# Attention values and denominators: a full-width product per head, or two half-width products that share the array

## The diff under test

Both heads' products of one span are now made together: the weights are 64 columns, V for bank 0 of psV and ones for bank 1, and head h writes partitions 64h to 64h + 63. Bank 0 then holds the values of both heads, bank 1 the denominators of both. The `sel` weights are laid out to match. Each span has four products of 64 weight columns where it had two of 128. Each eviction is one copy of 128 partitions instead of two copies of 64.

```diff
@@ def den(m):  (ScalarE)
-                act.activation(den_[0:DH, cols], psV[DH:P, 0], ACT.Copy)
-                act.activation(den_[DH:P, cols], psV[0:DH, 1], ACT.Copy).then_inc(e["den_made"], 1)
+                act.activation(den_[:, cols], psV[:, 1], ACT.Copy).then_inc(e["den_made"], 1)
@@ def values(F):  (TensorE)
-                for h in range(2):
+                for part in range(2):
                     if f in (0, 3):
                         c = f // 3
-                        pe.matmul(psV[:, h], sel[:, n % 2 * 2 + h], eT[:, 512 * c:512 * (c + 1)], start=True, stop=False,
+                        pe.matmul(psV[:, part], sel[:, n % 2 * 2 + part], eT[:, 512 * c:512 * (c + 1)], start=True, stop=False,
                                   skip_group_check=True)
+                for part in range(2):
                     for j, c, at in FILLS[f]:
                         q, w = span(j, c)
-                        ins = pe.matmul(psV[:, h, q - 512 * c:q - 512 * c + w], V3[:, j, DH * (1 - h):DH * (3 - h)],
-                                        E[:, F % 4, h, at:at + w], start=False, stop=(f + 1 in ENDS), skip_group_check=True)
+                        for h in range(2):
+                            ins = pe.matmul(psV[DH * h:DH * (h + 1), part, q - 512 * c:q - 512 * c + w],
+                                            V3[:, j, DH * (1 - part):DH * (2 - part)], E[:, F % 4, h, at:at + w],
+                                            start=False, stop=(f + 1 in ENDS), skip_group_check=True)
                 ins.then_inc(e["pv_made"], 1)
@@ def null_selectors():  (VectorE, once)
-                    ch.link(dve.scalar_tensor_tensor(out=sel[:, i, at:at + DH], in0=vl[:], scalar=ident[:, 64 + i:65 + i],
+                    ch.link(dve.scalar_tensor_tensor(out=sel[:, i - i % 2, at:at + DH], in0=vl[:], scalar=ident[:, 64 + i:65 + i],
                                                      in1=selt[:], op0=ALU.mult, op1=ALU.add))
-                    ins = dve.tensor_copy(sel[:, i, DH - at:2 * DH - at], sel1[:, i:i + 1].to_broadcast([P, DH]))
+                    ins = dve.tensor_copy(sel[:, i - i % 2 + 1, at:at + DH], sel1[:, i:i + 1].to_broadcast([P, DH]))
@@ def ev(n, c):  (VectorE)
-                for h in range(2):
-                    rows = slice(DH * h, DH * (h + 1))
-                    ins = dve.tensor_copy(AO[rows, n % 8, 512 * c:512 * (c + 1)], psV[rows, h])
-                ins.then_inc(e["ev_made"], 1)
+                dve.tensor_copy(AO[:, n % 8, 512 * c:512 * (c + 1)], psV[:, 0]).then_inc(e["ev_made"], 1)
```

## What the kernel has to compute

```python
# x: (4, 1024, 512); 16 heads of 64; one k and one v head
xn = ln(x, g_norm)
q = l2norm(xn @ Wq) * q_scale            # (b, 16, n, 64)
k, v = split(xn @ Wkv)                   # (b, n, 64) each; the null row is put in front
k = l2norm(k) * k_scale
sim = einsum('bhid,bjd->bhij', q, k) * 8 + attn_bias      # causal
attn = softmax(sim)
out = einsum('bhij,bjd->bhid', attn, v)
x = x + ln(out @ Wout, g_out)
x = x + moe(x)                           # 8 experts, top 2, and a shared expert
```

## Where the time went without the edit

| | |
|---|---|
| median of 3 runs | 2259.43 us (2255.22 to 2259.95) |
| the profiled execution | 2258.9 us, span 2257.2 us |
| TensorE busy | 2107.2 us (93%), 10478 matmul records |
| weight loads busy | 1446.9 us (64%) |
| VectorE busy | 1351.0 us (60%) |
| ScalarE busy | 903.0 us (40%) |
| mean granted clock of TensorE | 0.973 |
| attention's value products | 158.6 to 1428.3 us of the span |

### Profiler output for the unedited kernel

How to read it: one execution, slowest core, us unless ns; L and a number is a source line. 1 busy time by engine, 2 the same in 40 slices (tenths; PEclk the granted TensorE clock), 3 DMA queues, 4 the chain that set the end, 5 groups by cost and what they waited for, 6 DMA issues and landing times. The chain is left out here.

```text
span 2257.2 us, 30909 instructions
## 1 busy us (share of the span) xinstructions
PE 2107.2 (93%) x10478; PEld 1446.9 (64%) x10479; DVE 1351.0 (60%) x2691; ACT 903.0 (40%) x1483; POOL 155.5 (7%) x201
## 2 busy tenths in 40 slices
PE   4679999999999999999999999939999999999998
PEld 2466666786666786666786665737864444444786
DVE  7757778757778757778767776673322222222576
ACT  3335555435555435555435555311112222222211
POOL 0000000000000000000000000024420000000354
PEclk9779999999999999999999999969999999999999
DMA  5152011133011133111123110146842222222576
GB/s 167 58 181 76 19 57 57 66 112 111 21 57 56 66 106 94 44 57 57 57 93 118 43 38 19 56 161 230 283 169 88 93 91 85 93 93 89 182 231 196
DMA packets 139071, 224.14 MB, mean 99 GB/s; under 512 B 19136, under 2 KB 68928, under 8 KB 136912
## 3 DMA queue, kind: packets, MB, share of 16 engines
q1 hardware_dynamic: 127600, 188.03, 25.8%
q0 software_dynamic: 10240, 33.56, 4.5%
q10 hardware_dynamic: 1120, 1.08, 0.1%
HBM read 142.87 MB, written 79.77 MB: 99 GB/s over the span
## 5 line engine op out<-in xcount | busy, mean ns | idle before, releaser
L788 PE MATMUL psV<-E,V 128*128 128x512 f32 (+3 forms) x1536 | 554.7, 495 | 0.0
L1133 DVE TENSOR_TENSOR E<-E,EB 128x1024 f32<-128x1024 f32 (+3 forms) x384 | 355.2, 954 | 110.9 <-ACT E L506 108.5
L506 ACT ACTIVATE E<-psS,negc 128x1024 f32<-128x1024 f32 (+1 forms) x320 | 323.6, 1022 | 193.5 <-PE psS L764 191.8
L788 PEld LDWEIGHTS psV<-E,V 128*128 128x128 f32 x1536 | 265.0, 190 | 181.4 <-issue 133.2
L1969 DVE TENSOR_TENSOR m_lh<-m_G,m_lh 128x256 f32<-128x256 f32 (+1 forms) x104 | 52.7, 507 | 359.1 <-ACT m_lh L1764 359.1
L1845 PE MATMUL m_G<-m_wgu,m_late 128*128 x576 | 259.1, 592 | 0.0
L764 PE MATMUL psS<-QT,KT 64*128 64x512 f32 (+3 forms) x2304 | 255.3, 358 | 1.1 <-ACT E L506 0.9
L764 PEld LDWEIGHTS psS<-QT,KT 64*128 64x128 f32 x2304 | 185.0, 187 | 64.3 <-issue 30.8
L1764 ACT ACTIVATE m_lh<-m_G 128x256 f32<-128x256 f32 (+1 forms) x104 | 46.7, 449 | 394.3 <-PE m_G L1845 216.5
L811 PE MATMUL psQ<-Wst,xnTh 128*128 128x256 f32 x896 | 187.9, 308 | 6.0 <-issue 5.2
L1845 PEld LDWEIGHTS m_G<-m_wgu,m_late 128*128 128x128 f32 x576 | 103.8, 190 | 103.3 <-issue 103.3
(11 more groups left out here) (310 smaller groups left out, 3433.2 us busy)
## 6 DMA issues: line engine op xcount, KB each, us to landing
EB<-bias_rows SPq DMA_DIRECT2D x32, 1024.0 KB, 6.1
sorted_rows<-zero SPq DMA_DIRECT2D x4, 4608.0 KB, 22.5
m_xq<-sorted_rows SPq DMA_DIRECT2D x72, 256.0 KB, 2.7
expert_rows<-m_yo SPq DMA_DIRECT2D x72, 256.0 KB, 2.0
Wst<-wq_parts SPq DMA_DIRECT2D x16, 1024.0 KB, 8.3
xtok<-in_x SPq DMA_DIRECT2D x8, 1024.0 KB, 9.0
xt<-in_x SPq DMA_DIRECT2D x32, 256.0 KB, 2.8
x_rows<-y SPq DMA_DIRECT2D x32, 256.0 KB, 2.0
```

Source lines behind the costliest of these rows:

```text
L506: act.activation(E[:, F % 4, :, 0:w], psS[F % 2][:, :, 0:w], ACT.Exp, bias=sb["negc"][:]).then_inc(e["exp_made"], 1)
L788: ins = pe.matmul(psV[:, h, q - 512 * c:q - 512 * c + w], V3[:, j, DH * (1 - h):DH * (3 - h)], E[:, F % 4, h, at:at + w], start=False, sto ...
L1133: ins = dve.tensor_tensor(E[:, F % 4, :, at:at + w], E[:, F % 4, :, at:at + w], EB[n % 2][:, :, q - P * j:q - P * j + w], ALU.mult)
```

## A guess before measuring

The prediction took TensorE to bound the attention stage. From 2259 us it added 100 for incomplete overlap of the halves and 20 for changes between whole-array and half-array products, less 9 for evictions: 2370 us, range 2250 to 2600.

## Measured

Slower: a run takes 0.71% more time than it did.

| | before | after |
|---|---|---|
| median | 2257.78 us (4 runs, 2255.22 to 2259.95) | 2273.73 us (4 runs, 2273.38 to 2273.94) |
| the profiled execution's span | 2257.2 us | 2271.8 us |
| TensorE busy, matmul records | 2107.2 us, 10478 | 2136.1 us, 12014 |
| weight loads busy | 1446.9 us | 1366.3 us |
| VectorE, ScalarE busy | 1351.0, 903.0 us | 1302.4, 862.7 us |

The ratio is 1.0071, 95% interval 1.0053 to 1.0088: the change makes the kernel 16 us slower, clear of the noise but under 1%. The last row of the table, from the records in the two traces, puts 14.5 us of it inside attention, where the change acts; the two spans differ by 14.6 us.

The account below looks back on a forecast made before the run.

Parts of the forecast that it names:

- TensorE sets the time: In the attention stage, between 400 and 500 us, TensorE is busy 98.47 of 100 us, so it bounds the kernel.
- a product is two records: Value products, line 788: 1536 records for 768 products, 554.7 us; each 512-column record takes 0.43 us, two passes.
- halves by columns overlap: Value products on 64 columns each: the two halves overlap, but not wholly, as the scores' halves by rows do.
- the two records of one head hold the other half up: Value fills: one head's neighbouring records wait for each other, an estimated 3.1 us per pair of heads, 32 times: 100 us.
- my fifth step: In a value fill of one span, four steps become five, because the second record of a head must wait for the first.
- changes between whole and half array cost 20 us: On TensorE, switching between whole-array and half-array products adds an estimated 20 us.
- the shorter evictions give 9 us: 64 copies fewer on VectorE and 64 on ScalarE, 82 us of engine time; TensorE waited only 7.2 us; 9 us off.
- The strongest way to the other side: Value products: halves overlap fully, both heads' records side by side, only shorter evictions count: 2245 us; chance of faster 0.18.

## Looking back

### Why the direction was right and the size seven times too large

The forecast was 2370 us, 111 us slower; measured were 2273.73 us, 16 us slower. Below, a fill is one batch of value products of both heads, of one span of query positions or of two, and `sel` is the whole-array product that opens a group of fills. Each product leaves two records in the trace.

**That TensorE sets the time, and that a product is two records: right.** After the change TensorE is busy 98.80 of 100 us in the middle of attention, and 1536 products leave 3072 records.

**That halves by columns overlap: right. That the two records of one head hold the other half up, 100 us: wrong, and this step failed.** I let records start strictly in the order of the program, so that head 1 would run one record behind head 0 and a fill of four steps would have a fifth. The trace has no fifth step: two records, one of each half, start 7 ns apart, and such pairs follow each other by 0.43 us, the step of one whole-array record before. With each head's products put together in the queue, fills of one span still took 1.874 us against 1.868, with 13 ns between the heads; only in fills of two spans, with eight records of one head ahead, did one half stand empty at first, for four records, and the kernel took 2323.17 us. The Trainium skill, page "TensorE: Matmul & The Clock Gate", section "Part 3: Packing small matmuls — row/col tiling", calls matmuls "strict FIFO, no reordering" in start and end. By that rule my fifth step would be there; these traces do not agree, and the measurement decides: a half-array record starts ahead of earlier ones that wait for the other half.

**That changes between whole and half array cost 20 us: right in kind, half the size.** This is the main cause of the measured loss. At 245 places where the array kept its shape before, the next record now starts later, and its weight load, hidden behind the record ahead before, starts only together with it. From the last start ahead of such a place to the second start behind it, values of 256 columns and a projection took 333 ns before and 538 after, a transpose and values of 384 columns 434 and 576. Summed over the 245 places that is 40 us. As a direct test, `sel` products put between the two banks' values, 128 changes more with the same products, took 2292.64 us, 18.9 us more or 0.148 us each. Twice as many records without a change of shape are not the cause: with 768 records more, and as many weight loads, the kernel before took 2258.98 us against 2256.98. The Trainium skill, page "TensorEngine Tiling (Array Packing)", section "Key Properties", says that changing the tiling mode, and not just the tile, drains TensorE; the traces agree: the first projection record starts 309 ns after the last 256-column value record, where another value record follows after 216.

The price stood in the kernel before. There the array changes shape between values and scores, and the start of the scores comes 523 ns after the last 512-column value record, where another value record comes after 429. I read neither. These 94 ns would have given 23 us for 245 places; the rest of the 40 us is the weight load that is no longer hidden.

**That the shorter evictions give 9 us: right.** With the two copies of 64 partitions put back on VectorE and on ScalarE, the kernel after took 2284.14 us, 10.4 us more.

**The sum as measured.** Changes of shape +40 us, shorter weight loads behind scores -5 us, shorter evictions -10 us: +25, against +16. Most of the other 9 us can be found in the traces. With the half-array products but each eviction in two copies, the 64 steps to a group's first `sel` sum to 20.0 us where they were 23.1 before, and the 48 steps from scores to a product other than values to 33.8 where they were 36.4: 6 us of waits that TensorE had anyway and that the added time now fills. The granted clock stood at its lower level, 1.2 GHz, for 17.1 us of attention before and 13.7 after, which is worth 2 us. What remains is near 1 us.

The strongest way to the other side, full overlap with only the evictions counting, 2245 us, had the overlap right. Its size does not follow from my own 9 us for the evictions, which give 2250. It failed because it left the changes of shape out: their 40 us outweigh the 10 us of the evictions and the 5 us of the shorter weight loads.

### What to carry to other kernels

Two half-array products that ran together took the time of one whole-array product here, 0.43 us for a pair of 512-column records, so such a change gained nothing in the array itself; count what it does around it. Count each place where a whole-array product now meets a half-array one, at 0.14 to 0.2 us here, and look for the price in the trace of the kernel as it is, at a place where the shape already changes. Measure it up to the second record behind the change, since the first record's weight load is no longer hidden either: up to the first record it was about 94 ns here, up to the second 142 to 205. Do not count a wait by what the profile puts down to one engine alone: the evictions were worth 10.4 us, and the waits put down to them fell by 4.3.

### What the runs showed of the hardware

A copy out of PSUM of 128 partitions by 512 columns took 689 ns on VectorE and 598 ns on ScalarE; of 64 partitions by 512 columns 688 and 594 ns. With each head's products put together in the program, TensorE started a record of the free half of the columns 13 ns after one of the busy half, with three more records of the busy half waiting ahead of it in the program; with seven waiting it did so only after 0.92 us (729.07 to 729.99 us), when three were left.
